# One pipeline of attention, norms and routing: another order of the stages inside a step, normed rows turned a step later, weights in half matrices

## What was changed

Four things change, with no other arithmetic:

- TURN_N has lag 16 instead of 15, and it stands before the logits in the same step.
- The order of the stages inside a step is another on three engines:

| engine | before | after |
|---|---|---|
| TensorE | V, logits, counts, OUT, K, numerators, TURN_A, TURN_X, queries, key-value sums, TURN_N | V, counts, TURN_X, OUT, TURN_N, K, TURN_A, logits, numerators, key-value sums, queries |
| ScalarE | gate exp, weights' high part, V copy, key exp, at_hi, xt_hi, query exp, nt | gate exp, V copy, xt_hi, weights' high part, nt, at_hi, key exp, query exp |
| VectorE | (step 2: query biases), weights' low part, routing and norm of x, x1, keys, x1n, attention, key map, at_lo, xt_lo, query map | xt_lo, weights' low part, (step 5: query biases), routing and norm of x, x1, keys, at_lo, x1n, key map, attention, query map |

- The four attention weights are loaded, split and waited for in halves of 256 rows, and the first two are loaded before x tiles 1 and 2.
- The logits and counts of the last batch go to bank 3 instead of bank 5.

The core of the diff:

```diff
-        RESIDUAL, NUM, TURN_A, OUT, TURN_N, LOGIT = 13, 13, 14, 15, 15, 16
+        RESIDUAL, NUM, TURN_A, OUT, TURN_N, LOGIT = 13, 13, 14, 15, 16, 16
...
+        def logit_bank(b):
+
+            return bank[5] if b < B - 1 else bank[3]
+
...
                 if m >= 2:
-                    sp.wait_ge(st_lo, m - 1)
-                sp.dma_start(stage[:, m % 2, :].rearrange("p (c d) -> p c d", c=KC),
-                             w.rearrange("(c p) d -> p c d", p=P)).then_inc(st_landed[m % 2], 16)
+                    sp.wait_ge(st_lo, 2 * (m - 1))
+                for half in range(2):
+                    sp.dma_start(matrix_half(m, half), w[256 * half:256 * (half + 1), :].rearrange("(c p) d -> p c d", p=P)) \
+                        .then_inc(st_landed[2 * (m % 2) + half], 16)
...
             load_x(0)
+            load_matrix(0, wv_t)
             load_x(1)
-            load_matrix(0, wv_t)
+            load_matrix(1, wk_t)
             load_x(2)
-            load_matrix(1, wk_t)
...
-                staged(act, m)
-                nc.scalar.activation(whi[MATRICES[m]][:], stage[:, m % 2, :].rearrange("p (c d) -> p c d", c=KC),
-                                     ACT.Copy).then_inc(st_hi, 1)
+
+                for half in range(2):
+                    act.wait_ge(st_landed[2 * (m % 2) + half], 16 * (m // 2 + 1))
+                    nc.scalar.activation(whi[MATRICES[m]][:, 2 * half:2 * half + 2, :], matrix_half(m, half), ACT.Copy) \
+                        .then_inc(st_hi, 1)
...
-                step(ve_.tensor_copy(lg[:], bank[5][:, 0:R].rearrange("p (t e) -> p t e", e=E)))
+                step(ve_.tensor_copy(lg[:], logit_bank(b)[:, 0:R].rearrange("p (t e) -> p t e", e=E)))
...
                 assert k[1] == PARTS[4 + c], k[1]
 
             for t in range(STEPS):
-                if t == 2:
+                v = tile_at(t, TURN_X)
+                if v is not None:
+                    cols = slice(P * (v % NT), P * (v % NT + 1))
+                    dve.wait_ge(xt_hi_done, v + 1)
+                    split_lo(bank[0], xt_lo[:, :, cols], xt_hi[:, :, cols], xt_lo_done)
+                for m_ in range(KC):
+                    if t == MATRIX_STEPS[m_]:
+                        matrix_lo(m_)
+                if t == QUERY - 1:
                     dve.wait_ge(small_landed, 80)
                     ve_.tensor_scalar(bq_neg[:], bqt[:], -1.0, None, ALU.mult).then_inc(bq_ready, 1)
                     ve_.tensor_scalar(bq_one[:], bqt[:], 1.0, None, ALU.add).then_inc(bq_ready, 1)
-                for m_ in range(KC):
-                    if t == MATRIX_STEPS[m_]:
-                        matrix_lo(m_)
                 b = batch_at(t, ROUTE)
                 if b is not None:
                     route_logits(b)
...
                     residual(v)
                 v = tile_at(t, VK)
                 if v is not None:
+                    if v == 0:
+                        dve.wait_ge(small_landed, 80)
                     keys(v)
-                v = tile_at(t, OUT)
-                if v is not None:
-                    normalize_x1(v)
-                v = tile_at(t, NUM)
-                if v is not None:
-                    attention(v)
-                v = tile_at(t, VK)
-                if v is not None:
-                    keys_mapped(v)
                 v = tile_at(t, TURN_A)
                 if v is not None:
                     dve.wait_ge(att_hi_done, v + 1)
                     split_lo(bank[7], at_lo[:, v % 2], at_hi[:, v % 2], att_lo_done)
-                v = tile_at(t, TURN_X)
-                if v is not None:
-                    cols = slice(P * (v % NT), P * (v % NT + 1))
-                    dve.wait_ge(xt_hi_done, v + 1)
-                    split_lo(bank[0], xt_lo[:, :, cols], xt_hi[:, :, cols], xt_lo_done)
+                v = tile_at(t, OUT)
+                if v is not None:
+                    normalize_x1(v)
+                v = tile_at(t, VK)
+                if v is not None:
+                    keys_mapped(v)
+                v = tile_at(t, NUM)
+                if v is not None:
+                    attention(v)
                 r = tile_at(t, QUERY)
                 if r is not None:
                     queries_mapped(r)
...
             def routing_bank(t, cums_before):
 
                 if t > NUM:
                     pe.wait_ge(at_done, min(NTILES, t - NUM))
                 if t >= ROUTE:
-                    pe.wait_ge(lg_read, min(B, (t - ROUTE) // NT + 1))
+                    pe.wait_ge(lg_read, min(B - 1, (t - ROUTE) // NT + 1))
                 if cums_before >= ROUTE + 2:
-                    pe.wait_ge(cum_read, min(B, (cums_before - ROUTE - 2) // NT + 1))
+                    pe.wait_ge(cum_read, min(B - 1, (cums_before - ROUTE - 2) // NT + 1))
 
...
+                v = tile_at(t, TURN_X)
+                if v is not None:
+                    pe.wait_ge(xn_done, v + 1)
+                    if t > TURN_N:
+                        pe.wait_ge(nt_done, t - TURN_N)
+                    if v >= 1:
+                        pe.wait_ge(xt_lo_done, v)
+                    turn(bank[0], xn[:, v % 2, :]).then_inc(xt_full, 1)
...
+                v = tile_at(t, TURN_N)
+                if v is not None:
+                    pe.wait_ge(x1n_done, v + 1)
+                    pe.wait_ge(xt_lo_done, min(NTILES, t - TURN_X + 1))
+                    if v >= 1:
+                        pe.wait_ge(nt_done, v)
+                    turn(bank[0], x1n[:, v % 2, :]).then_inc(nt_full, 1)
...
+                v = tile_at(t, TURN_A)
+                if v is not None:
+                    pe.wait_ge(at_done, v + 1)
+                    if v >= 1:
+                        pe.wait_ge(x1_done, v)
+                    turn(bank[7], at[:, v % 2, :]).then_inc(att_full, 1)
+                v = tile_at(t, LOGIT)
+                if v is not None:
+                    b, i = v // NT, v % NT
+                    if v == 0:
+                        pe.wait_ge(small_landed, 80)
+                    pe.wait_ge(nt_done, v + 1)
+                    if b < B - 1:
+                        routing_bank(t, t - 1)
+                    elif i == 0:
+                        pe.wait_ge(kvd_done, 2 * B)
+                    for k in range(KC):
+                        ins = mm_(logit_bank(b)[:, E * i:E * (i + 1)], nt[:, k, :], gw[:, k, :], start=(k == 0),
+                                  stop=(k == KC - 1))
+                    ins.then_inc(lg_full, 1)
```

More of the change, by code:

```diff
@@ L163, in moe_block @@
         r_landed = [n_(f"r_landed{i}") for i in range(RRING)]
-        st_landed = [n_(f"st_landed{i}") for i in range(2)]
+        st_landed = [n_(f"st_landed{i}") for i in range(4)]
         small_landed = n_("small_landed")
@@ L243, in tiles_of, with matrix_half @@
             return (n >> 4) & 3, (n >> 2) & 3, n & 3, n >> 6
-        def staged(eng, n):
-            eng.wait_ge(st_landed[n % 2], 16 * (n // 2 + 1))
+        def matrix_half(m, half):
+            return stage[:, m % 2, 1024 * half:1024 * (half + 1)].rearrange("p (c d) -> p c d", c=KC // 2)
         def alloc_b():
@@ L594, in _ @@
                     nc.scalar.activation(gt[:], gt[:], ACT.Exp).then_inc(lg_exp, 1)
-                for m_ in range(KC):
-                    if t == MATRIX_STEPS[m_]:
-                        matrix_hi(m_)
                 v = tile_at(t, VK)
@@ L604, in _ @@
                         .then_inc(v_done, 1)
+                v = tile_at(t, TURN_X)
+                if v is not None:
+                    act.wait_ge(xt_full, v + 1)
+                    if v >= 8:
+                        act.wait_ge(q_full, KC * (v // 4 - 1))
+                    split_hi(bank[0], xt_hi[:, :, P * (v % NT):P * (v % NT + 1)], xt_hi_done)
+                for m_ in range(KC):
+                    if t == MATRIX_STEPS[m_]:
+                        matrix_hi(m_)
+                v = tile_at(t, TURN_N)
+                if v is not None:
+                    act.wait_ge(nt_full, v + 1)
+                    if v >= 1:
+                        act.wait_ge(lg_full, v)
+                    nc.scalar.activation(nt[:], bank[0][:].rearrange("p (c t) -> p c t", c=KC), ACT.Copy).then_inc(nt_done, 1)
+                v = tile_at(t, TURN_A)
+                if v is not None:
+                    act.wait_ge(att_full, v + 1)
+                    if v >= 2:
+                        act.wait_ge(o_full, v - 1)
+                    split_hi(bank[7], at_hi[:, v % 2], att_hi_done)
+                v = tile_at(t, VK)
+                if v is not None:
                     act.wait_ge(kt_done, v + 1)
@@ L610, in _ @@
                     nc.scalar.activation(ke[:], ke[:], ACT.Exp, scale=-1.0).then_inc(ke_done, 1)
-                v = tile_at(t, TURN_A)
-                if v is not None:
[L613 to L616, removed]
-                v = tile_at(t, TURN_X)
-                if v is not None:
[L619 to L622, removed]
                 r = tile_at(t, QUERY)
@@ L633, in _ @@
```

(42 more changed lines are left out.)

## The computation

```python
def reference(x, ...):                       # x: (4, 1024, 512), 16 heads of 32
    h = layernorm(x)
    q, k, v = (heads(h @ w.T + b) for w, b in ((q_w, q_b), (k_w, k_b), (v_w, v_b)))
    qp, kp = elu(q) + 1, elu(k) + 1
    kv = einsum('bhsd,bhse->bhde', kp, v)
    z = einsum('bhsd,bhd->bhs', qp, kp.sum(axis=2))[..., None]
    x = x + merge(einsum('bhsd,bhde->bhse', qp, kv) / (z + 1e-6)) @ o_w.T + o_b
    h = layernorm(x)                         # 4096 rows
    gates = softmax(h @ gating_w)            # 8 experts, top 2, normed; capacity 1280 rows each
    # each expert: relu(rows @ w1[e] + b1[e]) @ w2[e] + b2[e]  (512 -> 2048 -> 512)
    return x + weighted_sum_of_the_chosen_experts(h)
```

## The kernel as it stood

| what | value |
|---|---|
| median of 3 runs | 2196.49 us (2196.18 to 2200.57) |
| the profiled execution: time, span | 2200.48 us, 2198.9 us |
| TensorE busy | 2046.5 us (93%) |
| VectorE, ScalarE, GpSimd busy | 927.0, 599.5, 422.2 us |
| TensorE busy from 20 to 40 us, granted clock | 14.57 of 20 us, 0.83 |
| from 400 to 500 us | 92.46 of 100 us, 0.97 |
| from 560 to 600 us | 19.31 of 40 us, 0.60 |
| from 600 to 640 us | 0.00 of 40 us, 0.50 |
| what TensorE waited for longest in the first 660 us | gathered rows of the first expert 50.2 us, x1n 17.5 us (9 times), the first xt_lo 14.9 us, nt 8.5 us |
| one of the 12 matmuls of a product | 0.23 or 0.43 us |
| four transposes of a turn (line 1178) | 0.44 to 1.13 us |
| low part of a turned tile (xt_lo, line 764) | 0.67 us |

### Profiler output for the unedited kernel

The page is one execution under the profiler, slowest core; times in us unless marked ns, Lnnn a source line. Parts: engine busy times, 40 slices in busy tenths (PEclk is TensorE's granted clock), DMA queues, the critical chain, the costliest instruction groups (busy, mean ns, idle before and its releaser), DMA issues.

```text
span 2198.9 us, 28790 instructions
## 1 busy us (share of the span) xinstructions
PE 2046.5 (93%) x10096; PEld 1770.4 (81%) x10097; DVE 927.0 (42%) x1757; ACT 599.5 (27%) x886; POOL 422.2 (19%) x472
## 2 busy tenths in 40 slices
PE   4999999987429999999999999999999999999996
PEld 3788888875328898999888988888899889889895
DVE  3354565566522335334623352334325424424432
ACT  2332333321201224222412241222213313323221
POOL 1012124142440211221212112102112202201221
PEclk9999999997659999999999999999999999999998
DMA  5212222141310224222512242233015305305221
GB/s 135 103 53 65 75 72 54 58 149 58 120 44 1 34 41 146 52 38 67 142 25 38 48 148 38 52 110 72 11 28 143 91 0 162 72 15 156 62 39 19
DMA packets 114836, 155.95 MB, mean 71 GB/s; under 512 B 28000, under 2 KB 60896, under 8 KB 114784
## 3 DMA queue, kind: packets, MB, share of 16 engines
q1 hardware_dynamic: 93152, 112.12, 16.1%
q0 software_dynamic: 21632, 43.16, 11.0%
HBM read 113.15 MB, written 42.09 MB: 71 GB/s over the span
## 4 chain that ended last, share of the span: by engine, by line
PE 89%; DVE 4%; issue 3%; POOL 1%; DMA 1%; ACT 1%; POOLq 0%; SPq 0%; DVEq 0%; ACTq 0%
PE bank L1170 28%; PE bank L1172 27%; PE bank L1171 27%; PE bank L1178 2%; PE bank L1306 2%; PE bank L1212 1%; PE bank L1284 1%; PE bank L1247 1%; DVE et_lo L1091 1%; POOL slot_table L460 1%; DMA bqt<-L_attn_q_b_dram 0%; DVE w_lo L770 0%; DVE stats L826 0%; DVE x L824 0%; DMA out_dram<-ys,tab_s 0%
## 5 line engine op out<-in xcount | busy, mean ns | idle before, releaser
L1105 DVE CAST h_hi<-h 128x512 fp32r<-128x512 f32 x320 | 141.8, 443 | 886.1 <-ACT h L675 861.0
L675 ACT ACTIVATE h<-bank,b_cur 128x512 f32<-128x512 f32 x320 | 220.0, 687 | 1019.5 <-PE bank L1172 1014.0
L1170 PE MATMUL bank<-et_hi,w_hi 128*128 128x384 f32 (+1 forms) x1280 | 456.8, 357 | 9.5 <-issue 6.2
L1172 PE MATMUL bank<-et_hi,w_lo 128*128 128x384 f32 (+1 forms) x1280 | 456.1, 356 | 0.0
L1171 PE MATMUL bank<-et_lo,w_hi 128*128 128x384 f32 (+1 forms) x1280 | 455.1, 356 | 0.0
L1172 PE MATMUL bank<-w_hi,h_lo 128*128 128x512 f32 x1072 | 420.9, 393 | 0.0
L1170 PE MATMUL bank<-w_hi,h_hi 128*128 128x512 f32 x1072 | 420.7, 392 | 0.0
L1171 PE MATMUL bank<-w_lo,h_hi 128*128 128x512 f32 x1072 | 420.3, 392 | 0.0
L537 POOL DMA_INDIRECT out_dram<-ys,tab_s x80 | 133.8, 1673 | 1067.3 <-ACT ys L662 1049.1
L1170 PEld LDWEIGHTS bank<-et_hi,w_hi 128*128 128x128 f32 x1280 | 241.4, 189 | 39.3 <-issue 7.5
L1171 PEld LDWEIGHTS bank<-et_lo,w_hi 128*128 128x128 f32 x1280 | 241.1, 188 | 25.2
(11 more groups left out here) (175 smaller groups left out, 2314.8 us busy)
## 6 DMA issues: line engine op xcount, KB each, us to landing
w_raw<-L_ffn_w_dram SPq DMA_DIRECT2D x128, 512.0 KB, 3.5
xb<-_attn_hidden_states_dram SPq DMA_DIRECT2D x32, 256.0 KB, 2.7
xr<-_attn_hidden_states_dram SPq DMA_DIRECT2D x32, 256.0 KB
out_dram<-x SPq DMA_DIRECT2D x32, 256.0 KB
normed<-x1n SPq DMA_DIRECT2D x32, 256.0 KB
normed<-zrow SPq DMA_DIRECT2D x1, 2048.0 KB, 8.3
out_dram<-zrow SPq DMA_DIRECT2D x1, 2048.0 KB, 12.9
b_cur<-L_ffn_b_dram SPq DMA_DIRECT2D x8, 256.0 KB
```

Source lines behind the costliest of these rows:

```text
L675: nc.scalar.activation(h32[:, mm % 2, :], h_bank[mm % 2][:], ACT.Relu, bias=b1_cur[:, mm:mm + 1]) \
L1105: ve_.tensor_copy(h_hi[:, mm % 4, :], h32[:, mm % 2, :]).then_inc(h_split_hi, 1)
L1170: mm_(out_, lh, rh, start=(first and c == 0), stop=False)
L1172: ins = mm_(out_, ll, rh, start=False, stop=(last and c == n - 1))
```

## A guess before measuring

TensorE was taken to bound the full steps, leaving only the start and the emptying pipeline open. 2196.5 less 11 (start) and 27 (end: 32 off, 5 given back) gave 2158 us, range 2142 to 2178.

## Timing with the edit

The kernel now needs 1.5% less time.

| kernel | median us | range, runs | ratio to before, 95% interval |
|---|---|---|---|
| before | 2196.81 | 2196.18 to 2200.57, 4 | 1 |
| changed | 2163.70 | 2163.19 to 2167.36, 4 | 0.9847 [0.9835, 0.9860] |

The changed kernel is 33.1 us faster. The profiled execution of before happened to be one of its slower ones (2200.48 us), so the two traces differ by 36.5 us: spans of 2198.9 and 2162.4 us. The second phase has no part in it: from the read of the last batch's logits to the end of the span it takes 1612.7 us before (2198.9 - 586.2) and 1613.0 us after (2162.4 - 549.4).

What follows compares the result with a forecast made beforehand.

Steps and rivals of the forecast that it cites:

- The end, by 27 us: Emptying pipeline: normed rows turned a step later save 32 us over eight steps, 5 given back; the sum takes off 27.
- Four us off in each of the last eight steps: Emptying pipeline, from about 474 us: 7 to 8 us a step instead of 11.75, 32 us off in all.
- one step of 11.75 us: Emptying pipeline before the change: time from one x1 to the next, through statistics, norm, turn, copy and logits.
- the 5 us that the forecast gave back: Emptying pipeline: loss for batch 2's routing ahead of x1 in three steps and the first expert's weight load delaying stores.
- The start, by 11 us: Kernel start: first product near 14 us instead of 22.39, next turns without their gaps; 11 us off.
- The three gaps of 2 to 3 us: Start: idle gaps before the K product and next turns, claimed to vanish; counted within the 11 us.
- The full steps gain nothing and lose nothing: First phase's full steps: TensorE is busy 100.00 of 100 us, so a new order inside the step gains nothing.
- the strongest way to a slower kernel: Full steps: later VectorE query maps and x splits, routing delaying x1; waits over 1.5 us each, 2205 us; slower 0.03.
- The first expert's weight load delays stores: Emptying pipeline: this load holds up stores; with batch 2's routing it makes up 5 us given back.
- The last batch's routing stays: End of first phase: 50 us from the last batch's last logits to the first expert, unchanged.

## Review

### Why the prediction was right, and where its steps were not

The forecast was 2158 us (2142 to 2178), 38 us less than before; measured were 2163.7 us, 33.1 less. The main cause of the outcome is the one that the forecast gave the most weight: the stretch in which the pipeline empties, from the copy of the last V product to the read of the last logits, fell from 146.3 to 121.6 us. That is 24.7 of the 36.8 us by which the last logits came earlier in the traces; the other 12.0 are the lead with which the full steps end. An output product no longer stands behind the second norm, turn, router's copy and logits of the tile before. TensorE's waits for the second norm's rows fell from 17.5 to 1.5 us and those for the router's copy from 8.5 to 1.4, while those for x1, the sum of the output product and the residual, rose from 2.2 to 15.8. In all TensorE stood 12.7 us less, and the same products took 12.1 us less, as the granted clock rose from 0.84 to 0.88.

- **The end, by 27 us.** Right in mechanism and nearly in size: 24.7 us. But it was put down to the later turn of the normed rows alone, and this step was wrong. With that lag alone the emptying took 131.3 us, with all of the change but the lag 130.2, and only both give 121.6. In time: the lag alone took off 18.2 us, undoing it in the changed kernel cost 15.7. The traces point to the order on VectorE, which now makes the low part of the attention rows ahead of the second norm and the attention: the output product waited 7.6 us for this low part with the lag alone and 0.7 us in the changed kernel. No run has that order by itself.
- **Four us off in each of the last eight steps.** Measured were 3.0: 8.2 us a step where it was 11.2. The forecast took one step of 11.75 us for all eight, which took 8.5 to 14.0 us, and expected 7 to 8. The last two are shorter than that (6.0 us, at a granted clock of 1.00); those with batch 2's routing ahead of x1 are longer (12.3, 9.6 and 9.0 us from x1 at 499.07 on). This routing is a part of the 5 us that the forecast gave back. Over the eight steps the granted clock was 0.79 before and 0.87 after. A matmul of 512 columns took 0.43 us in the half-clock stretches and 0.23 us in the others. The Trainium skill, page TensorE: Matmul & The Clock Gate, section "Wait — 56ns, not 53.3ns?", gives 426.7 ns at 1.2 GHz and 215.7 ns at 2.4 GHz from one start to the next; the trace agrees with the first, and has some 6% more than the second.
- **The start, by 11 us.** The term was met (12.0 us) by luck, by two errors that cancel. The lead was 23.8 us at the sixth tile, twice the forecast. The first product was expected near 14 us and started at 11.82. Earlier weights and the later wait for the biases alone brought 6.6 us; with the new orders and without these, the lead was 16.1 us. The three gaps of 2 to 3 us closed, as the forecast said in words, and the same products of the first tiles took 6.6 us less, at a granted clock of 1.00 instead of 0.87; this second part it did not price. Then 3.3 us went behind the sixth tile and 9 us in two of the full steps.
- **The full steps gain nothing and lose nothing.** The forecast had it that the full steps leave nothing to win, and nearly all of them took 15.0 us in both kernels. But they lost 9 us in two steps, where batch 0's gates, choices and positions stand ahead of x1 on VectorE: 19.0 and 20.8 us instead of 15. The forecast named this mechanism as the strongest way to a slower kernel, with over 1.5 us in each full step; it came in two steps only, those in which VectorE has the norm of x to do as well. With the routing moved behind x1 TensorE was busy in all of both steps, and the kernel took 2158.16 us; the last V copy came 10.8 us earlier, and 6.3 us of that were lost again at the end.
- **The first expert's weight load delays stores.** It was part of the 5 us that the sum gave back. The load of a residual tile did take 8.0 us to land behind the 4 MB, where the median was 2.9. The Trainium skill, page DMA: Bandwidth & Descriptors, section "Two DMAs through the same engine are not ordered", says that within one queue of one DMA engine descriptors start in order but are pipelined; the later landing agrees with that. But with the loads spread over eight steps the longest landing was 6.0 us, the emptying took 122.3 us instead of 121.6, and the kernel took 2164.02 us: nothing was won.
- **The last batch's routing stays.** So it did: TensorE's wait for the first gathered rows, the forecast's 50 us, is 50.2 us in both traces, and from the read of the last logits to the first turn of these rows it is 56.4 us before (586.2 to 642.6) and 56.3 us after (549.4 to 605.7). The logits' other bank has thus no part that shows; it wasn't tried by itself.

What stays open: the part of each engine's new order, at the start and at the end. And that of the 3.3 us that went between the sixth and the seventh tile: the trace has a wait of 2.51 us for the keys, behind the split of the output weights on VectorE, and matmuls at half clock behind it, but no run isolates them. Two groups of small VectorE operations that took 1 us longer than their like add to the two long steps; how much of the 9 us they are is not shown, but with the routing behind x1 nothing waited.

### What to carry to other kernels

In a software pipeline over several engines, look at the steps that are full and at those that fill and empty it as different kernels: where the bound engine is busy for all of a step, another order had next to nothing to win here, though it could lose, and at the ends each link between two products is on the path. Put what the next product needs ahead of what only a later step needs, on every engine, and give a long side chain (norm, turn, copy, small product) a step of its own; here each of the two alone won 15 to 16 us of the emptying, and both together 24.7. A burst of small operations that comes once in eight steps needs the same look: it is harmless only while it ends before the bound engine comes to what stands behind it.

### What the runs showed of the hardware

Behind a wait of 2.20 us TensorE went back to its half clock for a while. The chain behind the first of the two long waits, with the numerators and the key-value sums at nearly twice their usual time:

```profile
291.08 0.63 PE bank L1192 x4
291.71 0.79 PE bank L1268 x8
292.50 1.87 PE bank L1281 x8
294.38 1.68 PE bank L1293 x8
```

against the same stages in an undisturbed step:

```profile
420.45 1.00 PE bank L1281 x8
421.45 0.89 PE bank L1293 x8
```

The stretch of the numerators in the first of these steps has a granted clock of 0.50:

```profile
292.50:294.40 1.90, 1.90 (x11) 1.90 (x11) 1.60 (x3) 1.26 (x2) 0.34 (x1) 0.50 0.69 243
```

The granted clock of the whole step is 0.91. So of the 4.0 us by which it is too long, the wait itself is 2.2 us, and 1.7 us are these two stages at 1.2 GHz.

The length of the wait alone does not tell whether the clock falls. The kernel with the later turn alone has two waits of 2.15 us, one ending at 44.29 and one at 53.50 us. What came behind them:

```profile
44.30:46.60 2.30, 2.30 (x10) 1.91 (x11) 1.42 (x1) 0.85 (x1) 0.00 (x0) 1.00 0.94 7
53.50:57.20 3.70, 3.70 (x10) 2.91 (x11) 1.13 (x3) 0.00 (x0) 0.79 (x2) 0.57 0.56 180
```

Ten matmuls took 2.30 us behind the first and 3.70 us behind the second. In the kernel before, both of these waits were followed by the lower clock, which is how a start with the same waits can end 2 us apart.

A single small VectorE operation sometimes takes 1.0 us longer than its like: line 934 took 1.22 us at 286.76 and 0.22 us in batch 1; in the kernel before, the same operation took 1.22 us at 304.10. Nothing in the traces says why.
